# A weight ring of eleven slots instead of ten, with one direction's broadcasts moved to ScalarE's DMA queue

## The chip, the cores and the metric

The kernel runs on the 8 cores of one Trainium2 chip. Each core computes 4 of the 32 images and reads all weights itself; no core waits for another. The metric is the device time in microseconds of the slowest core. A core has TensorE (PE, matmuls), VectorE (DVE), ScalarE (ACT), GpSimd (POOL) and SyncE (SP, which here only issues DMAs), and 16 DMA engines that move data between HBM and its on-chip memory (SBUF).

## What is computed

`reference.py` chains five layers on 4 images x 49 tokens x 192 channels per core, each with a layer norm and a residual sum around it:

```
h = tok(x, W)                                  # patches (768 numbers) -> 192 channels
h = h + mamba_both_ways(_layernorm(h))         # fwd and bwd, 384 inner channels, 16 states
h = h + soft_moe(_layernorm(h))                # 64 experts, one slot each, 192 -> 768 -> 192
h = h + rwkv(_layernorm(h))
h = h + attention_and_top2_moe(_layernorm(h))
```

The second layer runs, for each direction, a recurrence over tokens for every channel and each of 16 states, with rows B and C (16 states x tokens) that are computed from the input:

```
dA = jnp.exp(d[..., None] * A)
h = dA * h + (d * u)[..., None] * b[:, None, :]
y = jnp.einsum('bdn,bn->bd', h, c)
```

The third layer sends 4 vectors through each of 64 experts (`w1` 192 x 768, `w2` 768 x 192, float32). Its weights are 75 MB, and every core reads them once.

## The kernel before, in words

Everything lies in one SBUF tensor, `arena`, which is cut into regions by hand. Its first part is the **ring**: `RING = 10` slots, each for one pair of experts, as one load of `w1` (`w1_load`, line L577) and one of `w2` (`w2_load`, L584) of 1152 KB each. There are 32 pairs, so 64 loads; the last `w2` is issued in two halves (L589). Pair p goes to slot p % RING. The first `EARLY_SLOTS = 4` slots are free from the start. The other slots overlap buffers of the recurrence and are loaded as those buffers fall out of use: `sp.wait_ge(...)` ahead of each `pair_load` says which.

The **recurrence** is 24 units (`ALL_UNITS`): direction s (0 forward, 1 backward), 3 chunks of 128 channels (c), 4 quads of 4 states (p); unit number = 12 s + 4 c + p. Per unit, ACT writes dA (`decay_unit`, L963), DVE multiplies by the B rows of quad p (`times_B`, L1247) and scans (L1255), POOL multiplies by the C rows (L757), and PE adds into y (`add_state`). DVE issues `times_B(at + 1)` ahead of `scan(at)`. The product of a unit is in one of 5 buffers, so `times_B(at)` waits until PE has added unit at - 5.

The B and C rows of a direction are needed on all 128 partitions. ACT copies them out of PSUM (`proj`), one DMA stores them to HBM (`bc_rows`, L617), and eight broadcasts of 392 KB read them back (L626 for B, L630 for C, one of each per quad). Both directions use the same `b_rows[p]` and `c_rows[p]`. Those of direction 0 are free at once; those of direction 1 may be overwritten when unit 8 + p has used them. Units 12 to 15 are the first that need the new rows. In the kernel before, SP issues all of it: `state_rows(1)` waits for the copy, stores, waits for the store, issues the fifth pair (number 4), then the eight broadcasts, each with its wait, B and C by turns.

The **experts** follow: 16 groups of two pairs. PE computes a group's hidden layer (`expert_hidden`), turns it and computes its output (`expert_output`). `w1_load(p)` for p >= RING waits for the hidden layer of the group that used the slot before (`s_h1`), `w2_load(p)` for its output (`expert_done`). SP issues in one fixed order. Loads for later layers follow behind the last pair, and two halves of the arena are used again by them.

Of the kernel before, what the change touches and what calls it, by code (L numbers as in the profile page):

```python
# [23 lines left out]
T = IMAGES * TOKENS  # L24
# [21 lines left out]
RING = 10  # L46
EARLY_SLOTS = 4
# [20 lines left out]
AT_DT_FIRST, AT_TANH, AT_X, AT_PROJ_PE, AT_PROJ, AT_STEP_PE, AT_STEP, AT_RATIO = 1, 1, 1, 2, 4, 4, (6, 6, 7), 8  # L68
AT_SQUARE, AT_DT = (8, 11), (8, 11)
# [56 lines left out]
def build_tower(nc, a, bc_rows, out):  # L126
    with ExitStack() as ctx:
# [8 lines left out]
        xh = sb("xh", [TILE, NT, D])  # L136
# [8 lines left out]
        ARENA = 52200  # L145
# [62 lines left out]
        tap_diag, xc, w_x = both(128, [DC * TAPS, 128]), both(128, [DC, IMAGES, PAD]), both(128, [DC, 64])  # L208
        half_b = both(128, [DC])
        assert R.at >= (EARLY_SLOTS + 1) * SLOT_W  # L210
        relu_t, e_t, g_t, tanh_t = (R.take(128, [DC, T]) for _ in range(4))
        w_dt, proj, xhT = both(RANK, [DI]), both(64, [T]), R.take(CH, [2, T])
        w_in = both(CH, [2, 2 * DI])
        assert R.at >= (EARLY_SLOTS + 2) * SLOT_W
        SET_W = 3 * T + 128
        sets = [R.take(128, [DC, SET_W])]
        assert R.at >= (EARLY_SLOTS + 3) * SLOT_W
        zs, w_out = [R.take(128, [DC, T])], [R.take(128, [DC, D])]
        b1_all = R.take(PARTS * PAIRS, [2 * HID])
        b_rows = [R.take(128, [QUAD, T])]  # L220
        sets.append(R.take(128, [DC, SET_W]))
        assert R.at - SET_W >= (EARLY_SLOTS + 4) * SLOT_W
# [13 lines left out]
        hbuf = R.take(128, [SLOTS, WIDE])  # L236
        P = Region(R.at)
        b_rows += [R.take(128, [QUAD, T]) for _ in range(1, QUADS)]
        c_rows = [R.take(128, [QUAD, T]) for _ in range(QUADS)]
        patches = P.take(128, [PATCH_CHUNKS, T])  # L240
        w_tok = P.take(128, [PATCH_CHUNKS, D])
        phi_sq = P.take(NE, [D])
        assert P.at <= R.at

# [6 lines left out]
        ys = R.take(128, [2, D])  # L251
# [14 lines left out]
        LATER_AT = PAIRS % RING  # L266
# [17 lines left out]
        late = Region(0, LATER_AT * SLOT_W)  # L284
# [6 lines left out]
        R = Region((LATER_AT + LATER_SLOTS) * SLOT_W, K_at)  # L291
# [275 lines left out]

        @block.sync
        def _(sp):
# [40 lines left out]
            def rows(s, p, at):  # L610
                return bc_rows[s, at + QUAD * p:at + QUAD * (p + 1), :].rearrange("n t -> (n t)")\
                    .partition_broadcast(128)
# [43 lines left out]
            for p in range(EARLY_SLOTS + 4, RING):  # L656
                pair_load(p)
# [1425 lines left out]
```

## Time and profile before

| | us |
|---|---|
| median of 3 runs (427.04 to 430.41) | 427.27 |
| profiled execution | 430.88 |
| its span on the slowest core (core 3) | 429.2 |
| spans of the 8 cores | 420.2 to 429.2 |
| busy: PE / DVE / ACT / POOL | 326.2 / 177.2 / 121.7 / 86.0 |
| moved by DMA | 95.20 MB, 94.54 MB of it read from HBM |

The profiled execution is 0.8% above the median and within the range of the three runs. All times in rows are microseconds from the span's start of the slowest core unless they are marked ns. In the slices of the page, one digit stands for 10.7 us.

### The profile page before, as it was taken

The numbers are of one execution on the slowest core, as the hardware profiler recorded it, in microseconds if no ns is written. First come the engines' busy times: TensorE is split into PE (matmuls) and PEld (weight loads), VectorE is DVE, ScalarE is ACT, GpSimd is POOL, SyncE is SP. The second block draws the span as 40 slices with busy tenths as digits, with TensorE's granted clock in tenths as the row PEclk, the third lists the DMA queues.
The fourth block names the chain that finished last, engine by engine and source line by source line (L and its number), as shares of the span: only waits on it lengthen the run. The fifth ranks groups of instructions, "written<-read, shape, count | busy, mean of one in ns | idle before, by whom it ended". The sixth has DMA issues, their size and how long they took to land.

```text
span 429.2 us, 7096 instructions; the slowest of 8 cores (420.2 to 429.2 us)
## 1 busy us (share of the span) xinstructions
PE 326.2 (76%) x2876; PEld 257.3 (60%) x2876; DVE 177.2 (41%) x353; ACT 121.7 (28%) x302; POOL 86.0 (20%) x143
## 2 busy tenths in 40 slices
PE   7773666666889878878865675566695898889997
PEld 7763555665778545455542344333483698589996
DVE  0464999699967211010000000000169635816101
ACT  2659369546501210101000000000133002334330
POOL 2830365356710000000000000001065201200000
PEclk9998589869899999999988988889598899999999
DMA  7979995954979899999999999999999500000000
GB/s 195 251 270 204 298 324 183 223 143 141 303 242 297 261 300 337 339 344 337 343 337 340 332 343 335 338 344 322 220 228 235 139 2 2 0 2 2 0 2 14
DMA packets 18732, 95.20 MB, mean 222 GB/s; under 512 B 4100, under 2 KB 5483, under 8 KB 10636
## 3 DMA queue, kind: packets, MB, share of 16 engines
q1 hardware_dynamic: 18700, 94.75, 72.9%
q8 instruction: 23, 0.38, 0.3%
q14 instruction: 9, 0.07, 0.1%
HBM read 94.54 MB, written 0.20 MB: 221 GB/s over the span
## 4 chain that ended last, share of the span: by engine, by line
DMA 37%; PE 31%; DVE 18%; SPq 5%; issue 5%; ACT 3%; DVEq 0%; ACTq 0%
PE ps L1520 29%; DMA arena<-in_e_w 26%; DMA arena<-bc_rows 6%; DMA bc_rows<-arena 3%; DVE arena L1255 3%; DMA arena<-in_e_b 2%; SPq L584 2%; DVE arena L1247 2%; SPq L571 2%; SPq L577 1%; ACT ps L963 1%; DVE arena L1218 1%; PE ps L1528 1%; ACT arena L853 1%; DVE arena L559 1%
## 5 line engine op out<-in xcount | busy, mean ns | idle before, releaser
L1520 PE MATMUL ps<-arena 128*32 128x192 f32 (+12 forms) x2072 | 199.0, 391 | 57.7 <-DMA arena<-in_e_w 20.3
L1520 PEld LDWEIGHTS ps<-arena 128*32 128x32 f32 (+10 forms) x2072 | 143.2, 136 | 100.0 <-issue 79.0
L1356 DVE COPY arena<-ps 128x384 f32<-128x384 f32 x32 | 16.3, 552 | 139.1 <-PE ps L1756 139.1
L853 ACT ACTIVATE arena<-ps 128x384 f32<-128x384 f32 (+9 forms) x56 | 22.7, 444 | 173.9 <-PE ps L1520 151.0
L1520 PE MATMUL ps<-arena,ident 128*128 128x196 f32 (+1 forms) x204 | 51.7, 412 | 25.4 <-POOL arena L757 19.6
L1520 PEld LDWEIGHTS ps<-arena,ident 128*128 128x128 f32 (+1 forms) x204 | 42.3, 229 | 32.4 <-POOL arena L757 22.6
L1520 PE MATMUL ps<-ident 128*128 128x128 f32 x448 | 60.1, 289 | 1.6 <-POOL ident L701 1.6
L1520 PEld LDWEIGHTS ps<-ident 128*128 128x128 f32 x448 | 56.7, 202 | 5.7 <-issue 3.9
L757 POOL TENSOR_TENSOR arena<-arena 128x784 f32<-128x784 f32 x22 | 41.2, 1873 | 51.4 <-DVE arena L1255 51.4
L1255 DVE TENSOR_TENSOR_SCAN arena<-ps,arena 128x784 f32<-128x784 f32 x24 | 42.5, 1776 | 0.0
L963 ACT ACTIVATE ps<-arena 128x192 f32<-128x192 f32 x96 | 34.9, 413 | 20.2 <-DVE arena L1255 20.2
L770 POOL MEMSET arena<- 128x192 f32 x14 | 3.6, 258 | 123.4 <-PE ps L1520 123.4
L1247 DVE TENSOR_TENSOR arena<-ps,arena 128x784 f32<-128x784 f32 x24 | 22.9, 956 | 9.1 <-DMA arena<-bc_rows 9.1
L1756 PEld LDWEIGHTS ps<-ident,arena 128*128 128x128 f32 x96 | 9.9, 141 | 21.4 <-ACT arena L853 20.3
L1756 PE MATMUL ps<-ident,arena 128*128 128x128 f32 x96 | 14.8, 291 | 9.7 <-ACT arena L853 9.7
L1095 ACT ACTIVATE arena<-ps,arena 128x196 f32<-128x196 f32 x30 | 11.0, 421 | 16.0 <-PE ps L1520 16.0
L1505 DVE SCALAR_TENSOR_TENSOR h<-ps,arena,h 98x192 f32<-98x192 f32 x8 | 3.0, 412 | 26.7 <-PE ps L1520 26.7
L853 ACT ACTIVATE arena<-ps,arena 96x196 f32<-96x196 f32 x4 | 2.0, 512 | 37.2 <-PE ps L1528 37.2
L719 POOL TENSOR_SCALAR arena<-ident,arena 128x128 f32<-128x128 f32 x12 | 7.0, 601 | 7.1 <-DMA arena<-in_channel 7.1
L559 POOL TENSOR_TENSOR arena<-arena 96x294 f32<-96x294 f32 x4 | 3.5, 910 | 22.1 <-ACT arena L853 22.1
L849 ACT ACT_TABLE_LOAD x6 | 7.7, 1283 | 0.1
L1218 DVE SCALAR_TENSOR_TENSOR arena<-arena 128x196 f32<-128x196 f32 (+1 forms) x4 | 6.6, 1647 | 0.2
(203 smaller groups left out, 189.8 us busy)
## 6 DMA issues: line engine op xcount, KB each, us to landing
arena<-in_e_w SPq DMA_DIRECT2D x63, 1152.0 KB, 27.7
arena<-bc_rows SPq DMA_DIRECT2D x16, 392.0 KB, 10.8
arena<-in_mlp_w SPq DMA_DIRECT2D x10, 576.0 KB, 15.3
arena<-in_e_w SPq DMA_DIRECT2D x2, 576.0 KB, 36.1
arena<-in_patches SPq DMA_DIRECT2D x2, 294.0 KB, 5.0
arena<-in_tok_w SPq DMA_DIRECT2D x2, 288.0 KB, 4.4
arena<-in_fwd_w_in SPq DMA_DIRECT2D x1, 576.0 KB
arena<-in_bwd_w_in SPq DMA_DIRECT2D x1, 576.0 KB
```

The lines of the kernel that those rows point to most:

```text
L571: sp.dma_start(dst, src).then_inc(loaded[key], 16)
L584: sp.dma_start(flat(ring2[k]), a["e_w2"][p]).then_inc(w2_loaded[k], 16)
L757: pool.tensor_tensor(hbuf[:, at % SLOTS, :], hbuf[:, at % SLOTS, :], flat(c_rows[p]), ALU.mult)\
L853: act.activation(dst, src, func, **kw).then_inc(s.taken["act"], 1)
L963: ins = act.activation(steps_of(dA[:, j * T:(j + 1) * T])[:, :, lo:lo + TOKENS - 1], steps_of(dt[s][:, c, :])[:, :, lo:lo + TOKENS - 1], A ...
L1095: ins = act.activation(hid[e % 2][:, 2 * m + j, :], half_bank(s_m1.at[i], j), ACT.Gelu, bias=mlp1b[e][:, 2 * m + j:2 * m + j + 1])
L1218: own.then(STT(dt[s][:, some], g_t[:, some], ATANH[1][0], dt[s][:, some], ALU.add, ALU.mult))
L1247: TT(quad(hbuf[:, at % SLOTS, :]), bank(DU_BANK, 128, 0, T).unsqueeze(1).broadcast_to([128, QUAD, T]), b_rows[p], ALU.mult).then_inc(times ...
L1255: dve.tensor_tensor_scan(way(v, s), way(decay_of(at), s), way(v, s), 0.0, ALU.mult, ALU.add)\
L1356: dve.tensor_copy(hidT[:, 3 * odd:3 * odd + 3, :].rearrange("p k n -> p (k n)"), place(s_hT, i, 128, 384)).then_inc(s_hT.taken["dve"], 1)
L1520: return pe.matmul(dst, lhsT, rhs, start=start, stop=stop)
L1756: ins = pe.transpose(bank(s_hT.at[i], 128, 128 * m, 128 * m + 128), hid_e[:, at:at + 128], ident[:, :])
```

## The change

Four things change together.

- `RING` is 11 and `EARLY_SLOTS` 5. The SBUF for it comes from a smaller scratch for descriptors that software would write (`dynamic_dma_scratch_size` 1024; `ARENA` grows from 52200 to 56088 words), and from placing the recurrence's buffers anew. The `xh` tensor is made 128 partitions high and serves the experts' sums (`ys`) too.
- Direction 0's broadcasts are issued as four B, then four C.
- Direction 1's store and broadcasts are issued by ACT, between its units: the store after unit 4's copy, the B row of quad p after `decay_unit(9 + p)`, the C row after `decay_unit(10 + p)`.
- SP's waits ahead of the pairs are written anew; the fourth and fifth last early loads are split.

```diff
-RING = 10
-EARLY_SLOTS = 4
+RING = 11
+EARLY_SLOTS = 5
+DGE_SCRATCH = 1024
...
+AT_B_ROWS, AT_C_ROWS = 9, 10
...
-        ARENA = 52200
+        ARENA = 56088
...
             def state_rows(s):
 
                 s_xp.wait_taken(sp, s)
                 sp.dma_start(bc_rows[s], proj[s][32:64]).then_inc(rows_stored, 16)
-                sp.wait_ge(rows_stored, 16 * (s + 1))
-                if s > 0:
-                    s_xp.wait_filled(sp, 1)
-                    pair_load(EARLY_SLOTS)
+                sp.wait_ge(rows_stored, 16)
                 for p in range(QUADS):
-                    used = UNITS * s - QUADS + p + 1
-                    if s > 0:
-                        sp.wait_ge(times_b, used)
-                    sp.dma_start(flat(b_rows[p]), rows(s, p, 0))\
-                        .then_inc(b_loaded[p], 16)
-                    if s > 0:
-                        sp.wait_ge(times_c, used)
-                    sp.dma_start(flat(c_rows[p]), rows(s, p, NS))\
-                        .then_inc(c_loaded[p], 16)
+                    sp.dma_start(flat(b_rows[p]), rows(s, p, 0)).then_inc(b_loaded[p], 16)
+                for p in range(QUADS):
+                    sp.dma_start(flat(c_rows[p]), rows(s, p, NS)).then_inc(c_loaded[p], 16)
...
             for p in range(2, EARLY_SLOTS):
                 pair_load(p)
-            state_rows(1)
+            s_xp.wait_filled(sp, 1)
+            pair_load(EARLY_SLOTS)
+            sp.wait_ge(rows_stored, 32)
+            s_z.wait_filled(sp, 2 * DC - 1)
+            pair_load(EARLY_SLOTS + 1)
+            sp.wait_ge(du_ready, 4)
+            sp.wait_ge(dA_ready, UNITS)
+            sp.wait_ge(summed, UNITS + 1)
+            pair_load(EARLY_SLOTS + 2)
             sp.wait_ge(z_ready, 2 * DC)
-            sp.wait_ge(du_ready, 4)
-            pair_load(EARLY_SLOTS + 1)
-            sp.wait_ge(dA_ready, UNITS)
-            sp.wait_ge(summed, UNITS)
-            pair_load(EARLY_SLOTS + 2)
-            sp.wait_ge(summed, ALL_UNITS - QUADS)
-            sp.wait_ge(times_b, ALL_UNITS - QUADS + 1)
             sp.wait_ge(b1_split, PARTS)
-            pair_load(EARLY_SLOTS + 3)
-            s_out.wait_filled(sp, 0)
-            for p in range(EARLY_SLOTS + 4, RING):
-                pair_load(p)
-            for g in range(RING // 2, NG):
-                for p in (2 * g, 2 * g + 1):
-                    w1_load(p)
+            w1_load(EARLY_SLOTS + 3)
+            sp.wait_ge(times_b, ALL_UNITS - 2)
+            sp.wait_ge(times_c, ALL_UNITS - 3)
+            w2_load(EARLY_SLOTS + 3)
+            sp.wait_ge(times_b, ALL_UNITS)
+            sp.wait_ge(times_c, ALL_UNITS - 2)
+            w1_load(EARLY_SLOTS + 4)
+            sp.wait_ge(last_times_c, DVE_UNITS)
+            sp.wait_ge(summed, ALL_UNITS - 3)
+            w2_load(EARLY_SLOTS + 4)
+            sp.wait_ge(summed, ALL_UNITS)
+            pair_load(EARLY_SLOTS + 5)
+            w1_load(RING)
+            w1_load(RING + 1)
+            w2_load(RING)
+            for g in range((RING + 1) // 2, NG):
+                if 2 * g > RING + 1:
+                    w1_load(2 * g)
+                w1_load(2 * g + 1)
                 for p in (2 * g, 2 * g + 1):
                     w2_load(p)
...
                 if at == AT_PROJ:
                     copy_out(s_xp, 1, proj[1], place(s_xp, 1, 64))
+                    s_xp.wait_taken(act, 1)
+                    act.dma_start(bc_rows[1], proj[1][32:64]).then_inc(rows_stored, 16)
+                for p in range(QUADS):
+                    if at == AT_B_ROWS + p:
+                        act.wait_ge(rows_stored, 32)
+                        act.wait_ge(times_b, UNITS - QUADS + p + 1)
+                        act.dma_start(flat(b_rows[p]), rows(1, p, 0)).then_inc(b_loaded[p], 16)
+                    if at == AT_C_ROWS + p:
+                        act.wait_ge(times_c, UNITS - QUADS + p + 1)
+                        act.dma_start(flat(c_rows[p]), rows(1, p, NS)).then_inc(c_loaded[p], 16)
```

On **SP**, in the stretch of the recurrence, the program stood like this (`bc_rows` is the HBM copy of the rows, `in_e_w` the experts' weights; L617 is the store, L626 and L630 the broadcasts):

```order
L617 DMA bc_rows<-arena 32x196 [waits xproj_taken_act]
L577 DMA arena<-in_e_w 128x2304 [waits xproj_filled,rows_stored]
L584 DMA arena<-in_e_w 128x2304
L626 DMA arena<-bc_rows 128x784 [waits times_b]
L630 DMA arena<-bc_rows 128x784 [waits times_c]
...
L577 DMA arena<-in_e_w 128x2304 [waits du_ready,z_ready]
L584 DMA arena<-in_e_w 128x2304
L577 DMA arena<-in_e_w 128x2304 [waits summed,dA_ready]
```

And with the change (L595 and L602 are now the loads of `w1` and `w2`):

```order
L595 DMA arena<-in_e_w 128x2304 [waits xproj_filled]
L602 DMA arena<-in_e_w 128x2304
L595 DMA arena<-in_e_w 128x2304 [waits z_filled,rows_stored]
L602 DMA arena<-in_e_w 128x2304
L595 DMA arena<-in_e_w 128x2304 [waits summed,dA_ready,du_ready]
L602 DMA arena<-in_e_w 128x2304
L595 DMA arena<-in_e_w 128x2304 [waits b1_split,z_ready]
```

The store and the eight broadcasts are gone from SP, and two pairs more (numbers 5 and 6) stand where the broadcasts stood.

On **ACT**, units 9 to 12 with the change (L981 is a unit's decay, L1002 a B broadcast, L1005 a C broadcast; before, the same rows without the DMAs):

```order
L981 ACTIVATE ps<-arena 128x4x48 x3
L1002 DMA arena<-bc_rows 128x784 [waits times_b,rows_stored]
L981 ACTIVATE ps<-arena 128x4x48 [waits scanned,a_neg_ready,dt_ready]
L981 ACTIVATE ps<-arena 128x4x48 x3
L1005 DMA arena<-bc_rows 128x784 [waits times_c]
L1002 DMA arena<-bc_rows 128x784 [waits times_b,rows_stored]
...
L943 ACTIVATE ps<-arena 128x196 [waits times_b,du_ready]
L1005 DMA arena<-bc_rows 128x784 [waits times_c]
L1002 DMA arena<-bc_rows 128x784 [waits times_b,rows_stored]
```

From unit 10 on, the C row of the quad before stands ahead of the B row, so the eight go out as B0, C0, B1, C1, B2, C2, B3, C3.

## Rows read from the trace of the kernel before

**Rows 1.** The page, the span in 40 slices: GB/s moved.

```profile
GB/s 195 251 270 204 298 324 183 223 143 141 303 242 297 261 300 337 339 344 337 343 337 340 332 343 335 338 344 322 220 228 235 139 2 2 0 2 2 0 2 14
```

**Rows 2.** Chain that ended last, last third: start, us, what.

```profile
181.72 38.80 DMA arena<-in_e_w
...
270.08 35.96 DMA arena<-in_e_w
...
426.14 0.42 DVE h L1505
```

**Rows 3.** The same chain in the recurrence.

```profile
32.10 10.04 DMA arena<-bc_rows
...
56.59 11.95 DMA bc_rows<-arena
...
69.39 13.88 DMA arena<-bc_rows
```

**Rows 4.** Timeline of DVE: start, us, line, tiles, idle before.

```profile
42.16 0.97 DVE L1247 TENSOR_TENSOR arena<-ps,arena 128x784 f32<-128x784 f32 x1 [4.66 <-DMA arena<-bc_rows]
...
79.35 0.33 DVE L1212 SCALAR_TENSOR_TENSOR arena<-arena 128x196 f32<-128x196 f32 x1
83.29 0.97 DVE L1247 TENSOR_TENSOR arena<-ps,arena 128x784 f32<-128x784 f32 x1 [3.61 <-DMA arena<-bc_rows]
...
89.66 0.97 DVE L1247 TENSOR_TENSOR arena<-ps,arena 128x784 f32<-128x784 f32 x1
...
92.24 0.95 DVE L1247 TENSOR_TENSOR arena<-ps,arena 128x784 f32<-128x784 f32 x1
...
95.33 0.96 DVE L1247 TENSOR_TENSOR arena<-ps,arena 128x784 f32<-128x784 f32 x1
```

**Rows 5.** Busy time by stretch: PE, PEld, DVE, ACT, POOL, then PEclk, DMA share, GB/s.

```profile
42.20:79.60 37.40, 23.82 (x98) 20.83 (x99) 37.16 (x38) 24.89 (x67) 18.62 (x11) 0.77 0.87 265
...
95.40:121.20 25.80, 19.42 (x98) 17.64 (x98) 25.80 (x25) 14.64 (x39) 16.51 (x9) 0.93 0.73 222
92.00:101.00 9.00, 7.31 (x38) 6.51 (x37) 9.00 (x12) 4.97 (x14) 5.86 (x4) 0.90 0.05 18
...
150.00:300.00 150.00, 105.91 (x1467) 63.83 (x1457) 14.30 (x28) 13.20 (x31) 7.09 (x36) 0.93 1.00 335
```

**Rows 6.** Timeline of SP, issues: start, duration of the issue, line, tiles.

```profile
31.63 0.43 SPq L630 DMA_DIRECT2D arena<-bc_rows  x1
...
36.36 1.65 SPq L630 DMA_DIRECT2D arena<-bc_rows  x1
...
40.92 0.77 SPq L584 DMA_DIRECT2D arena<-in_e_w  x1
...
72.75 0.33 SPq L630 DMA_DIRECT2D arena<-bc_rows  x1
...
144.00 0.80 SPq L577 DMA_DIRECT2D arena<-in_e_w  x2
```

**Rows 7.** Landing of single issues: L626 at 31.26, L630 at 31.63, 36.36 and 72.75, L584 at 40.92.

```profile
DMA to landing us min/median/max: 5.2/5.2/5.2
...
DMA to landing us min/median/max: 7.4/7.4/7.4
...
DMA to landing us min/median/max: 14.4/14.4/14.4
...
DMA to landing us min/median/max: 11.5/11.5/11.5
...
DMA to landing us min/median/max: 27.4/27.4/27.4
```

**Rows 8.** Timelines of ACT and POOL around the units that get DMAs.

```profile
72.55 2.84 ACT L963 ACTIVATE ps<-arena 128x192 f32<-128x192 f32 x8
76.71 1.46 ACT L963 ACTIVATE ps<-arena 128x192 f32<-128x192 f32 x4 [1.33 <-DVE arena L1255]
...
79.51 1.88 POOL L757 TENSOR_TENSOR arena<-arena 128x784 f32<-128x784 f32 x1 [0.98 <-DVE arena L1255]
```

More of the change, by code:

```diff
@@ L135, in build_tower @@
         h = sb("h", [TILE, NT, D])
-        xh = sb("xh", [TILE, NT, D])
+        xh_all = sb("xh", [128, NT, D])
+        xh = xh_all[0:TILE]
         ident = sb("ident", [128, 128])
@@ L206, in both, with ends_by @@
             return [R.take(parts, shape) for _ in range(2)]
-        tap_diag, xc, w_x = both(128, [DC * TAPS, 128]), both(128, [DC, IMAGES, PAD]), both(128, [DC, 64])
-        half_b = both(128, [DC])
[L210 to L214, printed above, removed]
+        def ends_by(slots):
+            assert R.at <= slots * SLOT_W, (R.at, slots * SLOT_W)
+        tap_diag, xc = both(128, [DC * TAPS, 128]), both(128, [DC, IMAGES, PAD])
+        w_x = [R.take(128, [DC, 64])]
+        ends_by(EARLY_SLOTS + 1)
+        w_in, w_dt, xhT = both(CH, [2, 2 * DI]), both(RANK, [DI]), R.take(CH, [2, T])
+        w_x.append(R.take(128, [DC, 64]))
+        half_b = both(128, [DC])
+        proj = [R.take(64, [T])]
+        ends_by(EARLY_SLOTS + 2)
+        proj.append(R.take(64, [T]))
+        relu_t, e_t, g_t = (R.take(128, [DC, T]) for _ in range(3))
         SET_W = 3 * T + 128
         sets = [R.take(128, [DC, SET_W])]
-        assert R.at >= (EARLY_SLOTS + 3) * SLOT_W
+        ends_by(EARLY_SLOTS + 3)
         zs, w_out = [R.take(128, [DC, T])], [R.take(128, [DC, D])]
+        tanh_t = R.take(128, [DC, T])
         b1_all = R.take(PARTS * PAIRS, [2 * HID])
-        b_rows = [R.take(128, [QUAD, T])]
+        P = Region(R.at)
+        b_rows, c_rows = [], []
+        for _ in range(2):
+            b_rows.append(R.take(128, [QUAD, T]))
+            c_rows.append(R.take(128, [QUAD, T]))
+        b_rows += [R.take(128, [QUAD, T]) for _ in range(2, QUADS)]
+        assert R.at >= (EARLY_SLOTS + 4) * SLOT_W + SLOT_W // 2
+        c_rows += [R.take(128, [QUAD, T]) for _ in range(2, QUADS)]
+        patches = P.take(128, [PATCH_CHUNKS, T])
+        w_tok = P.take(128, [PATCH_CHUNKS, D])
+        phi_sq = P.take(NE, [D])
+        assert P.at <= R.at
+        hbuf = R.take(128, [SLOTS, WIDE])
+        assert R.at - (SLOTS - 1) * WIDE >= (EARLY_SLOTS + 5) * SLOT_W
         sets.append(R.take(128, [DC, SET_W]))
-        assert R.at - SET_W >= (EARLY_SLOTS + 4) * SLOT_W
         xconv, dt, du = ([v[:, :, k * T:(k + 1) * T] for v in sets] for k in range(3))
@@ L235, in build_tower @@
             a_neg.append(C.take(128, [DC * NS]))
[L236 to L243, printed above, removed]
         R = Region(ring_end, K_at)
@@ L250, in build_tower @@
         cS = R.take(128, [2, T])
-        ys = R.take(128, [2, D])
+        ys = xh_all[:, :, :]
         P = Region(R.at, K_at)
@@ L262, in build_tower @@
         dbd = P.take(TILE, [NT, 2 * NE])
-        LATER_AT = PAIRS % RING
+        LATER_AT = 0
         LATER_SLOTS = 4
@@ L283, in build_tower @@
         exp2b = R.take(NX, [D])
-        late = Region(0, LATER_AT * SLOT_W)
+        late = Region((PAIRS - 2) % RING * SLOT_W, RING * SLOT_W)
         mlp1, mlp1b, mlp2 = [], [], []
@@ L290, in build_tower @@
             mlp2.append(at.take(128, [HC, D]))
-        R = Region((LATER_AT + LATER_SLOTS) * SLOT_W, K_at)
+        R = Region((LATER_AT + LATER_SLOTS) * SLOT_W, (PAIRS - 2) % RING * SLOT_W)
         x1 = R.take(TILE, [NT, D])
@@ L565, in unit, with rows @@
             return s, *divmod(u, QUADS)
+        def rows(s, p, at):
+            return bc_rows[s, at + QUAD * p:at + QUAD * (p + 1), :].rearrange("n t -> (n t)").partition_broadcast(128)
         @block.sync
@@ L608, in _ @@
             load("wout", b2_all, a["e_b2"])
-            def rows(s, p, at):
-                return bc_rows[s, at + QUAD * p:at + QUAD * (p + 1), :].rearrange("n t -> (n t)")\
-                    .partition_broadcast(128)
             def state_rows(s):
@@ L2073 @@
     images = [patches_laid_out(inputs["x"][IMAGES * c:IMAGES * (c + 1)]) for c in range(CORES)]
-    nc = bacc.Bacc("TRN2", target_bir_lowering=False, num_devices=1)
+    nc = bacc.Bacc("TRN2", target_bir_lowering=False, num_devices=1, dynamic_dma_scratch_size=DGE_SCRATCH)
     aps = {k: nc.dram_tensor(f"in_{k}", v.shape, mybir.dt.from_np(v.dtype), kind="ExternalInput").ap()
```

## The prediction

> **What bounds the kernel now.** I read the slices of the page first. From 150 us to about 300 us the core moves 330 to 344 GB/s, and in the 150 us before it less than that: 141 to 324 GB/s, with holes [rows 1]. The table of stretches says what that is: from 150 to 300 us the DMA share is 1.00 at 335 GB/s while PE is busy for 105.91 of 150 us; from 92 to 101 us the share is 0.05 [rows 5]. So the experts are bound by their weights, and the recurrence before them by something else. The chain that ended last agrees: from 181.72 us on it runs through weight loads with 36 to 39 us from issue to landing, and the last, issued at 270.08, lands at 306.04. From there 120.5 us of short steps follow to the end at 426.6 [rows 2]. These steps don't depend on the ring, and I leave them as they are. (The last waits for weights of later layers are behind the experts' loads in SP's queue before and after.)
>
> The end is then: when the stream of ring loads starts, plus its length. It starts when group 0's hidden layer is done and slots come free: two issues at 144.00 us [rows 6]. What sets that time is DVE. It is busy for 37.16 of the 37.40 us from 42.2 on and for 25.80 of the 25.80 us from 95.4 on [rows 5], and it stands still twice, each time for a broadcast of B rows: 4.66 us until 42.16 and 3.61 us until 83.29 [rows 4]. In the chain these are the broadcasts issued at 32.10 and 69.39, and ahead of the second the store at 56.59, which took 11.95 us behind weights [rows 3].
>
> **The change, part by part.**
>
> *One pair more ahead.* A load is 1152 KB = 1.18 MB, at 335 GB/s 3.52 us [rows 5]. Of 64 loads, 20 are issued before group 0 and 44 from 144.00 on; with 11 slots it is 22 and 42. That is **-7.0 us**, if the eleventh pair has landed by then. It waits for the last unit; DVE ends its unbroken stretch at 121.2 and the stream starts 22.8 us later. Three loads of 3.5 us behind that point fit in. The cover is idle DMA time, and the DMA will idle some 7 us more there. From then on every slot comes free with time to spare (the issue runs up to 38.80 us ahead of the landing [rows 2]), so I cost the odd number of slots, by which one group uses slots of two older ones, at nothing.
>
> *Direction 0's broadcasts, B first.* DVE waited for B1, which was third (issued at 32.10, landed at 42.14 [rows 3]). It now goes second. The second issue, at 31.63, landed after 7.4 us [rows 6, 7], at 39.07. So DVE starts **3.1 us** earlier. C0 becomes fifth and lands some 4 us after B1; POOL, which lags there by one unit, catches up within the five product buffers, so I cost it at nothing. All of DVE's work up to 79.68 [rows 4] moves by 3.1 us, and it could take unit 12 at 76.6.
>
> *Direction 1's store on ACT.* It goes out at about 53.5. The worst row is 11.95 us behind weights [rows 3]; even so it lands at 65.5, before the first broadcast wants it at 71. Nothing on the path. ACT pays for nine issues, 0.33 to 0.43 us each on SP where the queue was short [rows 6]; it had 1.33 us of idle time before unit 11 [rows 8], and of units 9 and 10 it was ahead. Nothing.
>
> *Direction 1's broadcasts beside weights.* This decides. ACT writes the decays of units 9 and 10 in one row from 72.55, 2.84 us for both [rows 8]; the B0 issue is between them, at 74.0 less 3.1, so about 71. What is in SP's queue at 71? The last broadcast of direction 0 lands at 36.36 + 14.4 = 50.8, and the fifth load behind it at 40.92 + 27.4 = 68.3 [rows 6, 7], 3.5 us each. Now there are nine (seven, and pair 5, which no longer waits for the store), so the queue holds weights until 50.8 + 9 x 3.5 = 82.3 even without broadcasts. Pair 6 goes out at about 80 (unit 10 leaves POOL at 81.4 less 3.1 [rows 8], then PE), pair 7 at about 93, after unit 12. So nearly all broadcasts have weights beside them, where before the pair of weights was ahead of them and they had the DMA to themselves.
>
> No row shows two queues at once. The ends: a broadcast passes as if alone, or it waits for every weight issued before it. Between them, the two queues take turns, one weight packet and one broadcast packet. Both kinds of load have 128 rows, so a broadcast then costs a whole weight load, 3.5 us, on top of its own time. I take the turns, as neither queue has a reason to be preferred. The Trainium skill (DMA: Bandwidth & Descriptors, Queues, rings and completion order) says just that: a DMA engine goes round the queues that have work, a packet at a time. No run here shows it yet.
>
> A broadcast's own time is bounded by rows: the one issued at 72.75 landed at 84.2, 0.96 us after the one before it at 83.27; seven of direction 0 took from 31.26 + 5.2 = 36.5 to 50.8, 2.0 us each [rows 3, 6, 7]. I take 1.2, nearer the lower, since weight packets now space the reads of one row. The fixed part is 5.2 us less one own time, about 3.5 (rounded). B0: 71 + 3.5 + 1.2 + 3.5 = 79, so DVE stands 2.6 us. By ACT's order B1 is third, B2 fifth and B3 seventh. B3 lands at 71 + 3.5 + 7 x 1.2 + 6 x 3.5 = 103.9; I count six weight loads, not seven, since the queue runs dry once before pair 7. Before, unit 15's product began at 95.33 [rows 4], and 12.0 us lie between units 12 and 15 when nothing is late. So B1 is late by about 3, B2 by 7 and B3 by 3 us, and unit 15 starts at 104.0: **+8.7 us** against before. The 3.1 us and the 3.61 us are inside this number, as gained and lost again. Behind unit 15, DVE runs without a gap as before, and the stream starts 8.7 us later.
>
> *The sum:* +8.7 - 7.0 = +1.7 us. The profiled execution has a span of 429.2 and a time of 430.88, which is 3.6 above the median of the runs; I put the difference on the median: 427.3 + 1.7 = **429.0 us**.
>
> With n weight loads between and an own time b, the sum is 7b + 3.5n - 27.7. For n = 5 and b = 1.0 it is -3.2, for n = 7 and b = 1.4 it is +6.6: 424 to 434 is this case's own range.
>
> **The rivals.**
>
> 1. *The broadcasts slip past the weights.* They are small, and the queue that ACT uses is empty. B0 lands at 71 + 5.2 = 76.2, before DVE wants it at 76.6, and the others in 1.0 to 2.0 us each. Unit 15 starts at 76.6 + 12.0 = 88.6, 6.7 us earlier than before, and with the 7.0 us the core gains 13.7. Other cores had no wait of 3.61 us to lose (the spans go down to 420.2), so the slowest gains less: 415. For it speaks that a broadcast moves a third of a weight load's bytes; against it, that the 16 engines are at a share of 1.00 in such stretches and something must stand back.
>
> 2. *The order of time holds.* Engines serve what was issued first, whatever the queue. B0 waits for the nine loads and lands at 82.3 + 1.2 = 83.5, about where it was. C0, B1, C1, B2 follow directly; C2 and B3 are behind pair 6: 82.3 + 5 x 1.2 + 7.0 + 2.4 = 97.7. That is 2.4 us late for unit 15, and 2.4 - 7.0 = -4.6: 422.7. The store at 56.59 behaved so, but within one queue. The Trainium skill (the same page, Issuing engines are not separate DMA queues) says that issuing from several engines saves only the sequencer's time; read strictly, ACT's queue then brings nothing and this case comes out.
>
> 3. *Slower: the broadcasts keep their high price.* Turns are taken, and a broadcast still costs 2.0 us of its own, as in direction 0, with n = 6 or 7: 7 x 2.0 + 3.5 x 6.5 - 27.7 = +9.0, 436.3. This decides from 7b + 3.5n = 32 on, with n = 6 from b = 1.6. For it speaks that all cores do their broadcasts at the same time; against it the row of 0.96 us.
>
> 4. *The eleventh pair is not ahead of group 0*, or something in its waits holds SP: the 7.0 us shrink to 3.5 or less, 432.5.
>
> **How the numbers follow.** Turns at my price have 0.48, rival 1 has 0.15, rival 2 0.13, rival 3 0.20, rival 4 0.04. A measurement of this kernel tells about 1%, 4.3 us, from no change. The first case gives 0.04 faster and 0.08 slower; rival 1 is faster, rival 2 for 0.08 of its 0.13; rival 3 is slower, rival 4 for half. Faster 0.27, same 0.43, slower 0.30. The range from 416 to 436 takes in rivals 2 and 4, the lower half of rival 3 and the near half of rival 1; what is left out is about 0.18.
>
> **What would show it.** The second row of DVE's wait for B rows at unit 12 should be 2 to 3 us, and three new ones at units 13, 14 and 15 of 3 to 7 us each; B broadcasts of direction 1 should take over 12 us from issue to landing for B2 and B3. The first wait for B rows should end at about 39. The first two ring loads behind group 0 should be issued at about 153, the DMA be idle for some 7 us before, and from there to the last landing there should be about 155 us. If direction 1 shows no waits at all, rival 1 is right, and my price for a shared queue is wrong. If unit 15 starts near 98 with B0 landing at 83, it is rival 2. If the stretch from group 0's issue to the last landing is not 7 us shorter than 162.0 us, the first term is wrong.

## The result, and the profile after

The change made the kernel slower by a little: 430.74 us (median of 20 runs, 428.39 to 433.35) against 428.56 us for the kernel before in the same measurement (20 runs). The ratio is 1.0053, 95% interval 1.003 to 1.0076, which is +2.3 us where +1.7 was predicted. The time itself, forecast at 429.0 us, came out 1.7 higher, since the 20 runs put the kernel before at 428.56 and not at 427.27. Ratios leave out the executions in a slower state that any kernel sometimes falls into, so they can differ a little from the quotient of two medians. The profiled execution took 430.72 us, with a span of 429.0 on core 5.

That sum is right because of two large parts that nearly cancel. On the page of the kernel after, core 5, the slices of GB/s answer to [rows 1]; behind them stand two queues (packets, MB, share of the 16 engines' span), the group of `times_B` (busy us, mean ns, idle time before it), and three groups of DMA issues (count, KB each, median us to landing):

```profile
GB/s 200 248 269 183 253 321 342 297 301 120 296 76 340 171 194 307 312 345 342 355 331 337 346 345 342 324 343 330 241 219 219 202 5 0 2 2 2 0 2 14
q1 hardware_dynamic: 17500, 91.51, 68.2%
q10 hardware_dynamic: 1200, 3.24, 2.7%
...
L1275 DVE TENSOR_TENSOR arena<-ps,arena 128x784 f32<-128x784 f32 x24 | 23.0, 959 | 14.1 <-DMA arena<-bc_rows 14.1
...
arena<-in_e_w SPq DMA_DIRECT2D x63, 1152.0 KB, 29.3
arena<-bc_rows SPq DMA_DIRECT2D x8, 392.0 KB, 10.0
arena<-bc_rows ACTq DMA_DIRECT2D x8, 392.0 KB, 18.1
```

The second queue, q10, is ACT's. The eight broadcasts on it took 18.1 us in the median from issue to landing, and DVE stood 14.1 us for broadcasts in four waits. The timeline of DVE shows them (start, us, line, idle before; it answers to [rows 4]):

```profile
38.19 0.97 DVE L1275 TENSOR_TENSOR arena<-ps,arena 128x784 f32<-128x784 f32 x1 [1.51 <-DMA arena<-bc_rows]
40.17 0.97 DVE L1275 TENSOR_TENSOR arena<-ps,arena 128x784 f32<-128x784 f32 x1 [1.01 <-DMA arena<-bc_rows]
...
83.73 0.97 DVE L1275 TENSOR_TENSOR arena<-ps,arena 128x784 f32<-128x784 f32 x1 [5.25 <-DMA arena<-bc_rows]
...
90.23 0.98 DVE L1275 TENSOR_TENSOR arena<-ps,arena 128x784 f32<-128x784 f32 x1
...
99.23 0.97 DVE L1275 TENSOR_TENSOR arena<-ps,arena 128x784 f32<-128x784 f32 x1 [6.34 <-DMA arena<-bc_rows]
...
102.35 0.96 DVE L1275 TENSOR_TENSOR arena<-ps,arena 128x784 f32<-128x784 f32 x1
...
107.49 2.29 DVE L1240 SCALAR_TENSOR_TENSOR arena<-arena 128x196 f32<-128x196 f32 x2
```

On this core units 12 and 14 waited, units 13 and 15 did not. The other cores differ: unit 12 waited on all eight (3.9 to 5.25 us), unit 13 on none, unit 14 for over 1 us on three, and unit 15 for 2.8 to 5.3 us on five. Unit 15 starts at 102.35, 7.0 us later than before. Behind it DVE has no gap, but the pair of instructions at 107.49 took 2.29 us. In the kernel before, DVE's timeline has the same pair (start, us), and beside the two stand POOL's instructions of that moment, of after and of before:

```profile
100.47 0.60 DVE L1212 SCALAR_TENSOR_TENSOR arena<-arena 128x196 f32<-128x196 f32 x2
...
107.71 1.84 POOL L775 TENSOR_TENSOR arena<-arena 128x784 f32<-128x784 f32 x1 [0.71 <-DVE arena L1283]
...
100.69 2.09 POOL L757 TENSOR_TENSOR arena<-arena 128x784 f32<-128x784 f32 x1 [0.71 <-DVE arena L1255]
```

That is the other 1.7 us. It goes with the waits: the seven cores that waited at unit 14 or 15 all have 2.28 or 2.29 us for this pair, and core 6, which did not wait there, has the short form (before the change two cores that never waited have the long one, so a wait is not its only cause):

```profile
99.66 0.61 DVE L1240 SCALAR_TENSOR_TENSOR arena<-arena 128x196 f32<-128x196 f32 x2
```

So the stream starts 7.0 + 1.7 = 8.7 us later: SP's issues (answering to [rows 6]) are at 84.24 for pair 6, 107.44 for pair 7, and 152.73 for the first two ring loads behind group 0, against 144.00. ACT's first four B broadcasts follow (start, duration of the issue), and then what the trace gives for each of these four, in the same order, from issue to landing:

```profile
84.24 0.33 SPq L595 DMA_DIRECT2D arena<-in_e_w  x1
...
107.44 0.33 SPq L595 DMA_DIRECT2D arena<-in_e_w  x1
...
152.73 1.24 SPq L595 DMA_DIRECT2D arena<-in_e_w  x2
...
71.62 0.35 ACTq L1002 DMA_DIRECT2D arena<-bc_rows  x1
...
72.79 0.49 ACTq L1002 DMA_DIRECT2D arena<-bc_rows  x1
...
77.78 0.68 ACTq L1002 DMA_DIRECT2D arena<-bc_rows  x1
...
80.64 0.56 ACTq L1002 DMA_DIRECT2D arena<-bc_rows  x1
```

```profile
DMA to landing us min/median/max: 12.1/12.1/12.1
...
DMA to landing us min/median/max: 17.4/17.4/17.4
...
DMA to landing us min/median/max: 21.4/21.4/21.4
...
DMA to landing us min/median/max: 20.5/20.5/20.5
```

So B0 lands at 83.7, B1 at 90.2, B2 at 99.2 and B3 at 101.1. The busy time by stretch (PE, PEld, DVE, ACT, POOL, then PEclk, DMA share, GB/s; it answers to [rows 5]) is, for the two stretches of the waits, the one before the stream, and the stream:

```profile
71.60:83.40 11.80, 7.60 (x31) 7.63 (x32) 6.82 (x10) 8.75 (x25) 3.73 (x2) 0.71 0.90 301
83.40:101.20 17.80, 7.17 (x25) 6.23 (x23) 11.00 (x10) 3.58 (x11) 3.93 (x2) 0.72 0.93 298
121.60:152.70 31.10, 26.66 (x215) 22.18 (x213) 21.02 (x55) 6.36 (x16) 5.14 (x7) 1.00 0.56 191
152.70:308.40 155.70, 112.66 (x1562) 68.35 (x1564) 16.83 (x33) 14.51 (x34) 7.55 (x38) 0.92 0.99 326
```

The eleventh pair has landed at 146.7, and from there to the stream's start the DMA is idle (share 0.01 from 146.8 to 152.7). The last ring load lands at 308.1 instead of 306.0. The stream is 155.4 us long instead of 162.0, the 6.6 us of the eleventh pair; in its place the recurrence is 8.7 us longer.

In the experiments the slowest core changes from run to run, so I also took from each profiled execution the mean over the 8 cores of four moments: when unit 12 and unit 15 start on DVE, when the first ring load behind group 0 goes out, and how long it is from there to the last ring landing. The ratio is that of the runs, to the kernel before on the same chip.

| kernel | ratio (95%) | unit 12 | unit 15 | stream starts | stream |
|---|---|---|---|---|---|
| before | 1 | 80.7 | 92.7 | 141.8 | 161.8 |
| after | 1.0053 (1.003 to 1.0076) | 82.5 | 98.6 | 148.7 | 153.3 |
| hold_pairs | 0.9777 (0.9714 to 0.984) | 79.0 | 91.1 | 139.8 | 155.8 |
| sp_rows_first | 0.9824 (0.9769 to 0.9879) | 78.2 | 90.7 | 140.0 | 155.1 |
| no_rows | 0.978 (0.973 to 0.983) | 78.1 | 90.1 | 138.8 | 155.5 |
| hold_pair6 | 0.988 (0.9839 to 0.9922) | 84.4 | 96.5 | 145.7 | 155.6 |
| act_ring10 | 0.9992 (0.9957 to 1.0026) | 80.5 | 92.6 | 141.3 | 162.8 |
| eleventh_late | 1.0255 (1.0203 to 1.0307) | 84.3 | 101.1 | 151.3 | 161.3 |
| sp_rows_behind5 | 0.992 (0.9893 to 0.9947) | 84.9 | 97.0 | 145.7 | 155.6 |
| c_rows_late | 0.995 (0.992 to 0.998) | 83.5 | 96.5 | 147.4 | 154.8 |
| dir0_turns | 1.0027 (0.9995 to 1.006) | 84.9 | 98.6 | 148.6 | 154.1 |
| small_packets | 1.0268 (1.0227 to 1.031) | 81.9 | 102.6 | 153.0 | 163.7 |

On the mean of the cores the last ring load of the changed kernel lands at 302.1 us, 1.5 earlier than before (303.6), and the mean span is 424.2 us against 425.7. So in these two executions the change helped the mean core and hurt the slowest one, which sets the time: the waits fall on the cores unequally.

### The profile page after: what moved, and what is told of

The parts are those of the page before. It is cut to its first block, busy times and chain, and to the rows that moved or that the text cites. A ratio compares the mean times of both kernels' runs of the same rounds, so it can differ in the third digit from the quotient of the medians.

```text
span 429.0 us, 7082 instructions; the slowest of 8 cores (414.1 to 429.0 us)
## 1 busy us (share of the span) xinstructions
PE 326.7 (76%) x2866; PEld 259.8 (61%) x2866; DVE 180.3 (42%) x353; ACT 122.3 (29%) x302; POOL 86.2 (20%) x143
## 4 chain that ended last, share of the span: by engine, by line
PE 36%; DMA 27%; DVE 23%; issue 7%; SPq 3%; ACT 3%; POOL 1%; DVEq 0%; ACTq 0%; POOLq 0%
PE ps L1548 34%; DMA arena<-in_e_w 18%; DMA arena<-bc_rows 7%; DVE arena L1283 5%; DVE arena L1275 3%; DMA arena<-in_e_b 2%; SPq L589 2%; ACT arena L871 1%; DVE arena L1384 1%; PE ps L1784 1%; SPq L607 1%; PE ps L1556 1%; DMA bc_rows<-arena 1%; DVE arena L573 1%; DVE arena L1240 1%
## 5 line engine op out<-in xcount | busy, mean ns | idle before, releaser
L1548 PE MATMUL ps<-arena 128*32 128x192 f32 (+11 forms) x2064 | 201.8, 392 | 59.5 <-DVE arena L1290 17.9
L1548 PEld LDWEIGHTS ps<-arena 128*32 128x32 f32 (+10 forms) x2064 | 145.7, 136 | 100.4 <-issue 75.2
L1548 PE MATMUL ps<-arena,ident 128*128 128x196 f32 (+1 forms) x204 | 49.4, 400 | 21.7 <-POOL arena L775 17.4
L1548 PE MATMUL ps<-ident 128*128 128x128 f32 x438 | 58.6, 288 | 1.6 <-POOL ident L719 1.6
L1548 PEld LDWEIGHTS ps<-ident 128*128 128x128 f32 x438 | 54.9, 201 | 5.3 <-issue 3.5
L981 ACT ACTIVATE ps<-arena 128x192 f32<-128x192 f32 x96 | 34.9, 414 | 24.0 <-DVE arena L1283 24.0
L1275 DVE TENSOR_TENSOR arena<-ps,arena 128x784 f32<-128x784 f32 x24 | 23.0, 959 | 14.1 <-DMA arena<-bc_rows 14.1
L1556 PE MATMUL ps<-ident,arena 98*96 98x98 f32 x24 | 4.0, 266 | 4.5 <-DVE arena L1177 4.2
## 6 DMA issues: line engine op xcount, KB each, us to landing
arena<-bc_rows ACTq DMA_DIRECT2D x8, 392.0 KB, 18.1
```

The source lines that it names most:

```text
L981: ins = act.activation(steps_of(dA[:, j * T:(j + 1) * T])[:, :, lo:lo + TOKENS - 1], steps_of(dt[s][:, c, :])[:, :, lo:lo + TOKENS - 1], A ...
L1275: TT(quad(hbuf[:, at % SLOTS, :]), bank(DU_BANK, 128, 0, T).unsqueeze(1).broadcast_to([128, QUAD, T]), b_rows[p], ALU.mult).then_inc(times ...
L1548: return pe.matmul(dst, lhsT, rhs, start=start, stop=stop)
L1556: ins = pe.transpose(bank(s.at[c], CH, t * TILE, (t + 1) * TILE), src[:, t, chunk(c)], ident[0:TILE, 0:TILE])
```

## The experiments

The question was what makes direction 1's broadcasts late: weights that share the DMA engines with them (my theory), or ACT as their issuer, its place between the units and its queue (the rival). All kernels are the changed one with the edit shown, except `act_ring10`.

**hold_pairs: the same broadcasts, with hardly any weights beside them.**

```diff
+            sp.wait_ge(b_loaded[QUADS - 1], 32)
             s_xp.wait_filled(sp, 1)
             pair_load(EARLY_SLOTS)
```

> The changed kernel, with SP waiting for direction 1's last B row (b_loaded of quad 3) ahead of pair 5, so that only the seven early loads can stand beside ACT's broadcasts. Theory 1 (turns between the two queues): B0 still shares with the end of the seven loads and costs 1 to 3 us at unit 12, units 13 to 15 show no wait, unit 15 starts near 91 instead of 102.3, the stream of ring loads starts near 140 to 142; about 9 us faster than the changed kernel, 421 to 423. Theory 2 (the broadcasts are late because ACT issues them: their place in its program, its order B0 C0 B1 C1, or a slow queue): waits at units 14 and 15 stay as they are, 430 to 432.

Measured: 0.9777. ACT still issues all eight, at the same places, and there is no wait at units 12 to 15 on any core, where 1 to 3 us had been expected at unit 12. The timeline of DVE and, for the B0 issued at 72.2, the time to its landing (core 6, the slowest):

```profile
79.15 0.97 DVE L1276 TENSOR_TENSOR arena<-ps,arena 128x784 f32<-128x784 f32 x1
...
DMA to landing us min/median/max: 5.8/5.8/5.8
```

B0 took 4.0 to 5.9 us on the eight cores, and in the changed kernel 10.8 to 12.2. It is not wholly without weights in `hold_pairs` either: the last of the seven early loads lands up to 5.3 us after B0's issue. The rival falls: the issuer is the same. The two pairs that are held back until 91 us are missed by nobody (the stream is as long as in `no_rows`, where nothing holds them). This is the fastest complete version that was run; its interval overlaps with that of `sp_rows_first`.

**sp_rows_first and no_rows: another issuer, and no broadcasts at all.** In `sp_rows_first`, SP issues direction 1's eight ahead of pair 5, and ACT none:

```diff
+            sp.wait_ge(rows_stored, 32)
+            for p in range(QUADS):
+                sp.wait_ge(times_b, UNITS - QUADS + p + 1)
+                sp.dma_start(flat(b_rows[p]), rows(1, p, 0)).then_inc(b_loaded[p], 16)
+                sp.wait_ge(times_c, UNITS - QUADS + p + 1)
+                sp.dma_start(flat(c_rows[p]), rows(1, p, NS)).then_inc(c_loaded[p], 16)
             s_xp.wait_filled(sp, 1)
             pair_load(EARLY_SLOTS)
...
-                for p in range(QUADS):
-                    if at == AT_B_ROWS + p:
...
```

> The changed kernel, with direction 1's store still on ACT, and its eight broadcasts on SP again, ahead of pair 5 and behind the seven early loads. Theory 1: nothing takes turns; B0 lands behind the seventh load at about 77, unit 15 starts near 89 to 91, stream from about 139; 10 us faster than the changed kernel, 419 to 422, and about the same as the kernel that holds the pairs. Theory 2 says the same of this one, as ACT issues no broadcasts; the two part in the other run.

`no_rows` drops ACT's eight broadcasts and the waits for them. It leaves out direction 1's rows: both directions use those of direction 0.

```diff
-                for p in range(QUADS):
-                    if at == AT_B_ROWS + p:
...
-                    dve.wait_ge(b_loaded[p], 16 * (s + 1))
+                    dve.wait_ge(b_loaded[p], 16)
```

> The changed kernel without direction 1's eight broadcasts (3.2 MB less to move; the second direction then computes with the first one's rows). This is the most that any cure of the waits can give. Theory 1 and theory 2: no waits at units 12 to 15, unit 15 near 88, stream from about 137; 11 to 13 us faster than the changed kernel, 418 to 420. A third view, that the late start has another cause (PE's or ACT's added work): under 5 us faster, over 425.

Measured: 0.9824 and 0.978. In `sp_rows_first` unit 15 still waits on three cores, by 0.3 to 2.1 us. With no broadcasts to wait for at all, the core gains as much as `hold_pairs` does with them (0.978 and 0.9777). So in `hold_pairs` they are fully hidden, and all that the broadcasts cost the changed kernel, about 2.7% or 11.7 us, is their meeting with weights. Whether SP or ACT issues them makes no difference that these intervals can tell. `no_rows` starts unit 15 at 90.1, not near 88 as expected.

**eleventh_late: what the ring brings.** The changed kernel, with the eleventh pair held until group 0's hidden layer (`s_h1` is filled twice per group, so index 1 is the second half of group 0):

```diff
+            s_h1.wait_filled(sp, 1)
             pair_load(EARLY_SLOTS + 5)
```

> The changed kernel, with the eleventh pair held until group 0's hidden layer, so that it goes with the stream and not ahead of it. If the ring's gain is two loads less behind group 0: 7 us slower than the changed kernel, 437 to 438, with 162 us from the stream's start to its last landing instead of 154. If the DMA was busy anyway before group 0 and the shorter stream has another cause: under 3 us slower.

Measured: 1.0255, 2.0% or 8.7 us more than the changed kernel. The stream is 161.3 us long on the mean, as before the change, and not 153.3. The ring's term is real. Part of the 8.7 us is not the ring's: in this run unit 15 started 2.5 us later than in the changed kernel's.

**hold_pair6: which weights.** Pair 5 goes out as in the change, pair 6 only behind direction 1's last B row:

```diff
+            sp.wait_ge(b_loaded[QUADS - 1], 32)
             sp.wait_ge(rows_stored, 32)
             s_z.wait_filled(sp, 2 * DC - 1)
             pair_load(EARLY_SLOTS + 1)
```

> The changed kernel with one wait more: SP issues pair 6 only when direction 1's last B row has landed. Pair 5 goes out as in the change, so B0 goes out with the same backlog of weights in SP's queue; what is taken away are the two loads that came into the turns from 84 us on. If the weights beside the broadcasts make each of the waits, B0 is as late as in the change (unit 12 at 82 to 83.5 us, mean of the cores), the broadcasts behind it come in 1.5 to 3 us each, unit 15 starts at 94 to 97 instead of 98.6, and the kernel is 2 to 4 us faster than the changed one, so 0 to 1% faster than before. If the later waits come from ACT's place in the units alone, unit 15 stays at 98 to 99 and the ratio at 1.00 to 1.01. If pair 6 then misses its use, the stretch from the ring's first issue to the last landing is longer than 156 us.

Measured: 0.988, 1.7% below the changed kernel's ratio. The timeline of DVE on core 5 (units 12 to 15):

```profile
84.62 0.97 DVE L1276 TENSOR_TENSOR arena<-ps,arena 128x784 f32<-128x784 f32 x1 [5.77 <-DMA arena<-bc_rows]
...
91.18 0.97 DVE L1276 TENSOR_TENSOR arena<-ps,arena 128x784 f32<-128x784 f32 x1
...
93.77 0.95 DVE L1276 TENSOR_TENSOR arena<-ps,arena 128x784 f32<-128x784 f32 x1
...
96.86 0.96 DVE L1276 TENSOR_TENSOR arena<-ps,arena 128x784 f32<-128x784 f32 x1
```

The wait at unit 12 is still there, as expected, and the one at unit 14 is gone: it is 12.2 us from unit 12 to unit 15, where it was 12.0 before the change and 18.6 after it. B0 took 12.6 us, with pairs 2 to 5 in SP's queue; the first two behind it still landed 3.5 and 3.0 us apart, and the five after that, when the weights were through, 1.0 to 1.5 us apart. On all eight cores the waits at units 14 and 15 are gone. So the wait at unit 12 belongs to the pairs up to number 5, and those at units 14 and 15 to pair 6. The time came out better than the 0 to 1% that I expected. On the mean unit 15 is 2.0 us earlier than in the changed kernel, though this run was 2.0 us behind it at unit 12.

**act_ring10: the second queue without the ring.** The kernel before, with `RING = 10` and its own memory plan, and the rows of direction 1 moved to ACT:

```diff
-            state_rows(1)
+            s_xp.wait_filled(sp, 1)
+            sp.wait_ge(rows_stored, 32)
+            pair_load(EARLY_SLOTS)
...
+                    act.dma_start(bc_rows[1], proj[1][32:64]).then_inc(rows_stored, 16)
+                for p in range(QUADS):
+                    if at == AT_B_ROWS + p:
...
```

> The kernel before, ring of ten pairs and its own memory plan, with the store and the broadcasts of direction 1 issued by ACT in the places that the change gives them; SP's queue holds four pairs before and pair 4 behind the store. This is the second queue without the eleventh pair. If what is queued on SP sets a broadcast's time, B0 meets at most seven weight loads that end at 68 to 76 us: it lands at 76 to 81 (mean of the cores), unit 12 starts 0 to 4 us earlier than the 80.7 of before, unit 15 at 89 to 95 instead of 92.7, and the kernel is within 1% of before, with no gain of the ring. If ACT's issuing by itself cost something, unit 15 would be at 98 or later and the kernel 1 to 2% slower than before.

Measured: 0.9992. B0 took 3.8 to 5.7 us, and DVE did not wait at units 12 to 15 on any core. On core 1, the slowest:

```profile
82.78 0.97 DVE L1259 TENSOR_TENSOR arena<-ps,arena 128x784 f32<-128x784 f32 x1
...
DMA to landing us min/median/max: 3.9/3.9/3.9
```

The same edit on ACT is harmless here, since the last weight in SP's queue had landed at 77, a microsecond after B0 was issued at 75.99. What hurts in the changed kernel is that the larger ring has filled SP's queue to beyond that point. The second queue alone brings nothing measurable either: the wait of [rows 4] at unit 12 was on two of the eight cores only (3.6 and 4.0 us), which is about 1 us on the mean.

**sp_rows_behind5: one queue, in order.** SP issues direction 1's rows behind pair 5. This is rival 2's mechanism built by hand.

```diff
             s_xp.wait_filled(sp, 1)
             pair_load(EARLY_SLOTS)
+            for p in range(QUADS):
+                sp.wait_ge(times_b, UNITS - QUADS + p + 1)
+                sp.dma_start(flat(b_rows[p]), rows(1, p, 0)).then_inc(b_loaded[p], 16)
...
             sp.wait_ge(rows_stored, 32)
```

> The changed kernel, with direction 1's broadcasts on SP, behind pair 5 and ahead of pair 6; the store stays on ACT. One queue, so the broadcasts wait for nine loads and then have the DMA to themselves. Theory 1: B0 lands near 83 to 84, later than or as in the changed kernel, but B1 to B3 follow without waits, so unit 15 starts at 96 to 97; about 3 us faster than the changed kernel, the same as the kernel before within 1%, and slower than the kernel with the rows ahead of pair 5 by 4 to 6 us.

Measured: 0.992. DVE waits once, 7.84 us at unit 12 on core 6, until all weights before it are through, and never again:

```profile
86.77 0.98 DVE L1272 TENSOR_TENSOR arena<-ps,arena 128x784 f32<-128x784 f32 x1 [7.84 <-DMA arena<-bc_rows]
```

Order of time costs more at unit 12 than the turns (84.9 against 82.5 us on the mean), and less in all. In the changed kernel the turns let pair 6 in between the later rows.

**c_rows_late and dir0_turns.** The first issues the B rows of direction 1 after units 9 to 12 and the C rows from unit 12 on. The second puts direction 0's rows back to B and C by turns.

```diff
-AT_B_ROWS, AT_C_ROWS = 9, 10
+AT_B_ROWS, AT_C_ROWS = 9, 12
...
+                for p in range(QUADS):
                     if at == AT_C_ROWS + p:
```

> The changed kernel, with ACT issuing direction 1's C rows two units later, so that the four B rows go first and the four C rows after them; weights beside them as before. Theory 1 (each broadcast pays in weight loads, in the order of its queue): B3 is fourth instead of seventh and lands 6 to 8 us sooner, unit 15 at 93 to 96; C rows land late and POOL may hold DVE by the five buffers near unit 17, so 2 to 6 us faster than the changed kernel. If order doesn't matter: within 1.5 us of it.

```diff
                 for p in range(QUADS):
                     sp.dma_start(flat(b_rows[p]), rows(s, p, 0)).then_inc(b_loaded[p], 16)
-                for p in range(QUADS):
                     sp.dma_start(flat(c_rows[p]), rows(s, p, NS)).then_inc(c_loaded[p], 16)
```

> The changed kernel, with direction 0's broadcasts issued B and C by turns as in the kernel before. DVE should start 2 to 3 us later (the second product at about 42 to 43 instead of 39). If this gain is lost again at unit 12, where B0 lands at 79 to 85 whatever DVE does: the time stays within 1.5 us of the changed kernel. If it reaches the end: 2 to 3 us slower.

Measured: 0.995 and 1.0027. With the C rows out of the way, units 12 to 15 follow each other nearly without waits (12.9 us apart on the mean, against 16.1), but B0 is as late as ever. The late C rows have a price of their own: POOL's products pile up behind them (four in a row from 100.64 us on core 3), the pair of instructions of the result section takes 2.7 to 3.9 us on five cores, and the stream starts 1.7 us later than in `hold_pair6`, which starts unit 15 at the same time. `dir0_turns` starts unit 15 at 98.6 as the changed kernel does. What B first gains at unit 1 (43.0 against 38.9) is given back, but not at once: unit 12 still starts 2.5 us later than in the changed kernel (84.9 against 82.5), and the rest goes in the waits of units 14 and 15.

**small_packets: are the turns strictly one packet each?** Each ring load goes out in three DMAs of a third of the columns, so that a weight packet has 3072 B instead of 9216 and about the size of a broadcast's 3136.

```diff
-                sp.dma_start(flat(ring1[k]), a["e_w1"][p]).then_inc(w1_loaded[k], 16)
+                for j in range(3):
+                    cut = slice(j * HID, (j + 1) * HID)
+                    sp.dma_start(flat(ring1[k])[:, cut], a["e_w1"][p][:, cut]).then_inc(w1_loaded[k], 16)
...
-                    pe.wait_ge(w1_loaded[p % RING], 16 * (p // RING + 1))
+                    pe.wait_ge(w1_loaded[p % RING], 48 * (p // RING + 1))
```

> The changed kernel, with each 1152 KB load of ring weights issued as three DMAs of a third of its columns, so that a weight row is 3072 and not 9216 bytes, about the size of a broadcast row. Theory 1, turns by packets: a broadcast then takes turns with packets a third as long, so that B0 takes 8 to 9 us from issue to landing instead of 12.1 and B3 lands 5 to 8 us sooner; unit 15 starts at 92 to 95 on the mean of the cores instead of 98.6. If the two queues share by bytes and not by packets: unit 15 stays within 2 us of where it was. The time itself may gain less, as three times as many issues load the stream: 422 to 432.

Measured: 1.0268, and a miss. B0 did become quicker (8.5 to 9.4 us on the eight cores instead of 10.8 to 12.2), as turns by packet would have it. But the later rows did not follow, and unit 15 started at 102.6 us where 92 to 95 had been expected: DVE's waits on core 0 are small at units 12 and 13 and large at 14 and 15. The stretch of the stream shows a second cost (columns as above; 335 GB/s in [rows 5], and 335 for the changed kernel from 160 to 300 us):

```profile
80.76 0.97 DVE L1279 TENSOR_TENSOR arena<-ps,arena 128x784 f32<-128x784 f32 x1 [1.37 <-DMA arena<-bc_rows]
...
88.37 0.97 DVE L1279 TENSOR_TENSOR arena<-ps,arena 128x784 f32<-128x784 f32 x1 [1.14 <-DMA arena<-bc_rows]
...
96.66 0.97 DVE L1279 TENSOR_TENSOR arena<-ps,arena 128x784 f32<-128x784 f32 x1 [5.62 <-DMA arena<-bc_rows]
...
103.86 0.98 DVE L1279 TENSOR_TENSOR arena<-ps,arena 128x784 f32<-128x784 f32 x1 [4.00 <-DMA arena<-bc_rows]
...
160.00:300.00 140.00, 101.11 (x1381) 60.31 (x1374) 13.29 (x26) 12.45 (x29) 5.99 (x26) 0.91 0.98 320
```

That the engines share is shown; that they share by strict turns of one packet is not. In the changed kernel's trace of core 5, from 74.9 to 84 us, ACT's queue has 286 packets and SP's 234, about 1.2 to 1. Why the later rows stay slow with small packets is open.

## Why the prediction came out right, and where it did not

**The ring, -7.0 us: right.** The stream is 6.6 us shorter on the slowest cores and 8.5 on the mean, and 6.0 to 6.7 on the mean in the versions of the ring that hardly wait (`hold_pairs`, `sp_rows_first`, `no_rows`); `eleventh_late` takes the gain away. The eleventh pair lands 6 us before the stream starts.

**Direction 0's B first, 3.1 us: right on the mean, too large on the slowest core.** B1 was second and DVE's last wait for it ended at 40.17 on core 5, 2.0 us earlier than on core 3 before; on the mean of the cores it is 38.9 against 42.1. By unit 11 it is 1.2 us on the slowest cores (75.57; by [rows 4], 79.35 less 2.6 for a unit) and 2.2 on the mean. That it brings nothing at unit 15 held (`dir0_turns`).

**The store on ACT, nothing: right.** It took 6.9 us beside weights, and had landed 9 us before B0 was issued.

**Turns between the queues: the sharing held, strict turns are not shown, and the terms were mis-sized.** B0 was priced at 3.5 + 1.2 + 3.5 = 8.2 us from the issue, and took 12.1. The fixed part of 3.5 came from a broadcast in an empty queue, the one issued at 31.26, of whose 5.2 us 0.9 passed before its first packet and 4.3 from there to its landing. Beside the weights it was 3.6 and 8.5 for B0, so both parts grew, and I had carried the fixed part over unchanged. DVE's wait at unit 12 was 5.25 us instead of 2.6. Afterwards I had taken too much: from B0 to B3 it was 17.4 us, not 24.9, as C2, B3 and C3 followed each other within 1 us each once the weights had run out at 100. The count of six weight loads up to B3 was right, though pair 6 went out at 84.24 and not at 80, and pair 7 at 107.44 and not at 93. The places of the waits were not right. I had B1 late by 3, B2 by 7 and B3 by 3; on core 5 B2 was late by 6.34 and the two others not at all. B3's landing at 101.1 was 1.2 us ahead of its use there, so B2 set unit 15, not B3; on five other cores unit 15 did wait for B3, by 2.8 to 5.3 us. The rule of the Trainium skill on turns (DMA: Bandwidth & Descriptors, Queues, rings and completion order) fits the sharing and the quicker B0 in `small_packets`. By the same section of the Trainium skill a packet typically holds several descriptors, while my sum took each row of 9216 or 3136 B for a packet; the later rows of `small_packets` go against that plain reading.

**Unit 15, +8.7 us: it was +7.0.** Two errors of opposite sign: B0 landed 4.7 us later than the sum had it (3.9 of it from issue to landing, and most of the rest because it was issued at 71.62), and from B0 to B3 it was 7.5 us less. **Behind unit 15 without a loss: wrong.** DVE lost 1.7 us in the pair of instructions at 107.49, which the sum did not have. So the start of the stream, +8.7, came out to the tenth by luck, and so did the change of the time to within a microsecond. The base was a chance too: the profiled execution of before, at 430.88 us, lies above all three runs then known (the highest is 430.41), and its core 3 is one of only two on which unit 12 waited.

**The rivals.** Rival 1 (the small transfers slip past) is refuted by the 12.1 us. Rival 2 (order of time) had a sign of its own, unit 15 near 98 with B0 landing at 83, and on the mean of the cores just that was seen (98.6 and 82.4). What decides against it is the order of the landings: on core 5 the two loads of pair 5, issued at 52.3 and 52.7, landed at 84.1 and 88.4, and B0, issued at 71.62, landed before both, at 83.7. Built by hand, order of time gives 0.992, which is 423.9 us on the prediction's base of 427.3, where I had 422.7. The rule of the Trainium skill on issuing engines (DMA: Bandwidth & Descriptors, Issuing engines are not separate DMA queues) holds for what the second queue brings: `act_ring10` is at 0.9992. Rival 3's own time of 2.0 us is neither confirmed nor far off: in `hold_pairs` and `act_ring10`, broadcasts that were queued behind one another with no weights about landed 0.9 to 3.2 us apart, 1.5 to 1.7 on the mean over all cores, between my 1.2 and its 2.0. Rival 4 (the eleventh pair is not ahead of group 0) is what `eleventh_late` builds, and the changed kernel doesn't do it.

The step that was missing is the cover that the change itself took away. I counted pair 5 into the backlog, but took the weights as given, and asked only how the two queues share. The runs show that this costs 2.7%: the same ring with direction 1's rows ahead of pair 5 gains 2.2% (`hold_pairs`) or 1.8% (`sp_rows_first`).

## What to carry to other kernels

In this kernel a small transfer that an engine waits for was only quick when almost no large ones were in flight, whichever queue carried it; the second queue did not put it ahead of them. When a ring becomes deeper, look at what its earlier loads now run beside, and hold them back until the small ones have landed if their own use is far away: here one wait turned +0.5% into -2.2%. When two large terms of a sum nearly cancel, test each alone, since the total says nothing on either.

## What the runs showed of the hardware

- A broadcast of 392 KB, issued on an empty queue, took 10.8 to 12.2 us on the eight cores while another queue held weights, and 3.8 to 5.9 us in `hold_pairs` and `act_ring10`, where at most the end of them was in flight. Its first packet begins 3.4 to 4.0 us after the issue in the changed kernel, and 1.0 to 2.1 us after it in those two. In `small_packets` it is still 3.5 to 3.8 us.
- Loads of a third of the columns (3072 B a row instead of 9216, three times as many issues) lowered the stream from 335 to 320 GB/s in the row above, and lengthened it from 153.3 to 163.7 us on the mean.
- Two instructions that read two `arena` operands, one on DVE and one on POOL, take turns. DVE's pair `L1240` is 0.6 us or 2.29 us long in the kernels before and after, with nothing between: 2.29 on 7 of 8 cores after the change, on 2 of 8 before it. It is short on all cores in `act_ring10`, `hold_pairs` and `no_rows`. In the pair at 107.49, POOL's product begins at 107.71 and holds DVE for its 1.84 us; in the pair at 100.47, POOL's is the one that is longer, 2.09. This agrees with the Trainium skill (SBUF — State Buffer, SBUF: two separate sides), by which DVE and GpSimd hold a shared pair of ports in turn, each for a whole instruction. What decides which of them goes first is open: in both kernels POOL's recorded start lies 0.03 us ahead of DVE's second instruction, and no run isolates it.
